# Rebuilding the opening of a macaron transformer layer: another order of weight products, loads, statistics and root computation

**Profiler page.** The page is one execution under the profiler, slowest core; times in us unless marked ns, Lnnn a source line. Parts: engine busy times, 40 slices in busy tenths (PEclk is TensorE's granted clock), DMA queues, the critical chain, the costliest instruction groups (busy, mean ns, idle before and its releaser), DMA issues.

```text
span 1664.2 us, 25252 instructions; the slowest of 8 cores (1655.0 to 1664.2 us)
## 1 busy us (share of the span) xinstructions
PE 1508.5 (91%) x7936; PEld 718.8 (43%) x7936; DVE 1159.8 (70%) x1874; ACT 980.8 (59%) x1263; POOL 321.6 (19%) x544
## 2 busy tenths in 40 slices
PE   3948699999999999999998899998899999899986
PEld 1424354454455445444443344444444444444433
DVE  0146677777777777777446778778777877877776
ACT  0324455555565565555557777766777776677742
POOL 3023222222222222222000011111111111111110
PEclk9989899999999999999999999999999999999988
DMA  9845333333332333331273033322333332223212
GB/s 154 207 70 143 99 114 127 127 127 127 127 108 95 127 127 103 108 119 53 102 196 108 14 114 127 126 74 93 113 115 114 127 127 76 96 108 115 89 64 89
DMA packets 35490, 185.16 MB, mean 111 GB/s; under 512 B 3360, under 2 KB 3360, under 8 KB 27168
## 3 DMA queue, kind: packets, MB, share of 16 engines
q1 hardware_dynamic: 27744, 168.88, 28.9%
q0 software_dynamic: 7616, 14.68, 5.9%
HBM read 114.34 MB, written 83.89 MB: 119 GB/s over the span
## 4 chain that ended last, share of the span: by engine, by line
PE 65%; ACT 14%; issue 9%; DVE 7%; DMA 3%; DVEq 2%; POOL 1%; ACTq 0%; POOLq 0%; SPq 0%
PE pp L276 35%; PE pp L269 25%; PE psT L282 4%; ACT rr L509 4%; ACT er L501 3%; ACT rr L502 2%; DVE tr L678 2%; DMA W<-A 2%; ACT tr L538 2%; DVEq L567 1%; DVE tr L697 1%; ACT rr L515 1%; DVE vb L666 1%; ACT L538 1%; DMA xr<-x 1%
## 5 line engine op out<-in xcount | busy, mean ns | idle before, releaser
L276 PE MATMUL pp<-u2f,W 128*128 128x512 bf16 x3072 | 696.7, 381 | 12.1 <-DVE tr L678 8.2
L269 PE MATMUL pp<-Mb,uf 128*128 128x512 bf16 x2048 | 470.2, 384 | 47.5 <-ACT uf L441 42.0
L276 PEld LDWEIGHTS pp<-u2f,W 128*128 128x128 bf16 x3072 | 295.0, 98 | 341.6 <-issue 20.1
L269 PEld LDWEIGHTS pp<-Mb,uf 128*128 128x128 bf16 x2048 | 201.4, 99 | 295.6 <-issue 61.7
L449 ACT ACTIVATE tr<-tr 128x1024 f32<-128x1024 f32 x64 | 67.7, 1057 | 337.6 <-DVE tr L591 337.6
L269 PE MATMUL pp<-W,vb 128*128 128x512 bf16 x1024 | 246.1, 396 | 14.4 <-DVE tr L697 12.9
L201 POOL TENSOR_SCALAR rs<-mv 128x1 f32<-128x1 f32 x128 | 43.5, 340 | 799.6 <-DVE mv L568 799.6
L565 DVE BATCH_NORM_STATS2 bst<-xr 128x6 f32<-128x512 f32 x192 | 131.7, 686 | 57.1 <-DMA xr<-x 55.4
L269 PEld LDWEIGHTS pp<-W,vb 128*128 128x128 bf16 x1024 | 102.6, 102 | 146.3 <-issue 41.2
L282 PE MATMUL psT<-ibf,u 128*128 128x128 bf16 x1536 | 119.1, 222 | 44.9 <-DVE uf L673 44.9
L608 DVE SCALAR_TENSOR_TENSOR er<-er,rr 128x512 f32<-128x512 f32 x128 | 88.1, 689 | 80.7 <-ACT rr L474 80.5
(11 more groups left out here) (49 smaller groups left out, 1562.5 us busy)
## 6 DMA issues: line engine op xcount, KB each, us to landing
xr<-x SPq DMA_DIRECT2D x16, 2048.0 KB, 12.6
y1sp<-xr SPq DMA_DIRECT2D x16, 2048.0 KB, 6.4
xr<-y1sp SPq DMA_DIRECT2D x16, 2048.0 KB, 10.2
out<-xr SPq DMA_DIRECT2D x64, 512.0 KB, 2.6
u2sp<-u2f SPq DMA_DIRECT2D x16, 1024.0 KB, 5.7
u2f<-u2sp SPq DMA_DIRECT2D x16, 1024.0 KB, 12.2
W<-A POOLq DMA_DIRECT2D x16, 256.0 KB, 29.5
W<-Wt POOLq DMA_DIRECT2D x8, 256.0 KB, 17.7
```

What stands on the lines that cost most here:

```text
L269: ins = t.matmul(out=pair[:, 512 * h: 512 * h + 512], lhsT=lhs[:, lcols(c): lcols(c) + 128], rhs=rhs[:, D * c + 512 * h: D * c + 512 * h + ...
L276: ins = t.matmul(out=bank, lhsT=w[:, D * d + 128 * c: D * d + 128 * c + 128], rhs=fm[:, TILE * d: TILE * d + TILE], start=(d == 0), stop=( ...
```

**Starting point.**

| core 7, the slowest | value |
|---|---|
| profiled execution: span of the slowest core | 1664.2 us |
| the run's own times, median of 3 | 1666.65 us |
| other cores' spans | 1655.0 to 1663.6 us |
| TensorE busy, 0 to 180 us | 110.7 us |
| TensorE busy / granted clock, 100 to 120 us | 10.33 us / 0.72 |
| TensorE busy / granted clock, 160 to 180 us | 9.02 us / 0.82 |
| TensorE busy / granted clock, 180 to 220 us | 38.04 us / 0.92 |
| TensorE / VectorE / ScalarE busy, 400 to 800 us | 400.0 / 303.5 / 224.6 us |
| DMA busy share, 20 to 40 / 55 to 60 / 80 to 100 us | 1.08 / 0.2 or less / 1.04 |
| one `bias1` / `resid1` on VectorE | 1.22 / 1.20 us |
| one `bn_stats` / `bn_aggr` on VectorE | 0.68 / 0.21 us |
| one `ffn1` of 16 matmuls, quick / slow clock | 3.61 / 5.94 us |
| Wk, Wv issued on GpSimd at | 64.69, 66.15 us |
| first matmul of K | 150.25 us |

**Computes.**

```python
def ffn(x):  return tanh(x @ W @ A1 @ A2 + bias)
x = x + 0.5 * ffn(layernorm(x))
u = layernorm(x)
Q, K, V = fmap(u @ Wq + bq), fmap(u @ Wk + bk), u @ Wv + bv     # fmap(t) = elu(t) + 1
KV, Ksum = sum_over_rows(K * V), sum_over_rows(K)               # per sequence of 2048 rows
x = x + gelu((Q * KV / (Q * Ksum + 1e-6)) @ Wo + bo)
x = x + 0.5 * ffn(layernorm(x))
```

**Patch.** P is now made by halves of Wt's columns: for each half, all eight 128-row blocks are accumulated at once in eight PSUM banks (`PB`, the three pairs and the two transpose banks) as the chunks arrive; ScalarE and VectorE evict alternate banks. The first four blocks of M are accumulated in the same way as the chunks of A2 arrive, the last four one after the other, each followed by one transpose of a normalized block of x. Tile 0 of x is loaded once A1 and the first half of Wt are there, `BF` behind it and `BO` behind tile 2. VectorE computes the statistics of eight blocks and normalizes six of them before its first `bias1`; the first blocks of `ffn1` rotate over three PSUM pairs instead of one. In both roots of the first phase GpSimd keeps only the power; adding epsilon and negating the mean go to VectorE (with a drain of VectorE's), the product of the two to ScalarE (`nb`). GpSimd issues Wk and Wv when all of P is multiplied, then does eight roots, then issues Wq when M is multiplied.

```diff
     def sync_program(s):
...
-        s.wait_ge(s_w1[NCH - 1], 32)
+        for c in range(NCH):
+            s.wait_ge(s_w1[0][c], 32)
         load_x(0)
-        s.wait_ge(s_a2[NCH - 1], 16)
+        s.dma_start(out=BF, in_=brow_d["bfn"].partition_broadcast(128)).then_inc(s_bf, 16)
+        for c in range(NCH):
+            s.wait_ge(s_a2[c], 16)
         load_x(1)
         load_x(2)
+        s.dma_start(out=BO, in_=brow_d["bo"].partition_broadcast(128)).then_inc(s_bo, 16)
...
     def gpsimd_program(g):
...
         for c in range(NCH):
-            load_chunk(W1, wt_d, c, s_w1[c])
-            load_chunk(W2, a1_d, c, s_w1[c])
+            load_chunk(W2, a1_d, c, s_w1[0][c])
+            load_chunk(W1, wt_d, c, s_w1[0][c], 0, 512)
+        for c in range(NCH):
+            load_chunk(W1, wt_d, c, s_w1[1][c], 512, D)
...
         def rstd_ln1(b):
...
-            g.tensor_scalar(out=r[:, 0:1], in0=m[:, 1:2], scalar1=1e-5, scalar2=None, op0=ALU.add)
-            g.drain()
             g.tensor_tensor(out=r[:, 1:2], in0=r[:, 0:1], in1=c_mhalf, op=ALU.pow).then_inc(g_r1, 1)
+
+        def rstd_ln2(b):
+            r = rs[2][b % 4]
+            g.wait_ge(v_s2, b + 1)
+            if b >= 4:
+                g.wait_ge(a_n2, b - 3)
+            g.tensor_tensor(out=r[:, 1:2], in0=r[:, 0:1], in1=c_mhalf, op=ALU.pow).then_inc(g_r2, 1)
...
-        rstd_ln1(0)
-        rstd_ln1(1)
-        g.wait_ge(p_pt, 8)
+        g.wait_ge(p_pt, 16)
         load(W1, wk_d, s_wk)
         load(W2, wv_d, s_wv)
-        for j in range(-7, NB):
-            if 0 <= j + 9 < NB:
+        for b in range(8):
+            rstd_ln1(b)
+        g.wait_ge(p_m, 8)
+        load(W3, wq_d, s_wq)
+        for j in range(-6, NB):
+            if 8 <= j + 9 < NB:
                 rstd_ln1(j + 9)
             if 0 <= j + 6 < NB:
-                rstd_act(j + 6, v_s2, a_n2, g_r2)
-            if j == -1:
-                g.wait_ge(p_m, 8)
-                load(W3, wq_d, s_wq)
+                rstd_ln2(j + 6)
...
     def tensor_program(t):
-        t.wait_ge(s_const, 96)
...
+        for h in range(2):
+            for c in range(NCH):
+                t.wait_ge(s_w1[h][c], 32 if h == 0 else 16)
+                for m in range(NCH):
...
+                    ins = t.matmul(out=PB[m], lhsT=W2[:, D * c + 128 * m: D * c + 128 * m + 128],
                                    rhs=W1[:, D * c + 512 * h: D * c + 512 * h + 512],
                                    start=(c == 0), stop=(c == NCH - 1))
...
         def k_chunk(k, c):
...
                 t.wait_ge(a_kr, n - 1)
+            else:
+                t.wait_ge(v_b1, 5 + n)
...
     def scalar_program(a):
...
         def norm2(b):
...
+            a.activation(out=nb[b % 4], in_=rs[2][b % 4][:, 2:3], func=AF.Copy,
+                         scale=rs[2][b % 4][:, 1:2]).then_inc(a_nb, 1)
+            a.wait_ge(a_nb, b + 1)
             a.activation(out=U[2 + b % 2], in_=XR[(b // 4) % 3][:, D * (b % 4): D * (b % 4) + D], func=AF.Identity,
-                         bias=rs[2][b % 4][:, 2:3], scale=rs[2][b % 4][:, 1:2]).then_inc(a_n2, 1)
+                         bias=nb[b % 4], scale=rs[2][b % 4][:, 1:2]).then_inc(a_n2, 1)
...
     def vector_program(v):
...
         def stats2(b):
...
+            moments(xrows(b), bst[1], mv[2][b % 4])
+            v.drain()
+            v.tensor_scalar(out=rs[2][b % 4][:, 2:3], in0=mv[2][b % 4][:, 0:1], scalar1=-1.0, scalar2=None, op0=ALU.mult)
+            v.tensor_scalar(out=rs[2][b % 4][:, 0:1], in0=mv[2][b % 4][:, 1:2], scalar1=1e-5, scalar2=None,
+                            op0=ALU.add).then_inc(v_s2, 1)
...
+        for b in range(4):
+            stats1(b)
+        for b in range(4):
+            norm1(b)
+        for m in range(4):
+            v.wait_ge(p_m, m + 1)
+            v.tensor_copy(out=Mb[:, D * m + 512: D * m + D], in_=PB[2 * m + 1]).then_inc(v_m, 1)
+        for b in range(4, 8):
+            stats1(b)
+        norm1(4)
+        norm1(5)
+        v.wait_ge(s_bf, 16)
+        v.wait_ge(s_bcol, 48)
+        bias1(0)
+        for b in range(5):
+            bias1(b + 1)
+            resid1(b)
+            stats2(b)
+            if b == 3:
+                norm1(6)
+        norm1(7)
+        stats1(8)
+        resid1(5)
+        stats2(5)
...
```

More of the change, by code:

```diff
@@ L64, in build_program @@
     rs = {n: [sb(f"rs{n}_{i}", 3) for i in range(4)] for n in (1, 2)}
+    nb = [sb(f"nb{i}", 1) for i in range(4)]
     c_mhalf, c_eps6 = sb("c_mhalf", 1), sb("c_eps6", 1)
@@ L68, in build_program @@
     psT = [nc.alloc_psum_tensor(f"psT{i}", [128, D], BF16).ap() for i in range(2)]
+    PB = [PP[i // 2][:, 512 * (i % 2): 512 * (i % 2) + 512] for i in range(6)] + [p.bitcast(F32) for p in psT]
     sem = nc.alloc_semaphore
-    s_const = sem("s_const")
-    s_w1 = [sem(f"s_w1_{c}") for c in range(NCH)]
+    s_ibf, s_bcol, s_bf, s_bo = sem("s_ibf"), sem("s_bcol"), sem("s_bf"), sem("s_bo")
+    s_w1 = [[sem(f"s_w1_{h}_{c}") for c in range(NCH)] for h in range(2)]
     s_a2 = [sem(f"s_a2_{c}") for c in range(NCH)]
@@ L84, in build_program @@
     p_q, p_t3, p_o, p_f2 = (sem(n) for n in ("p_q", "p_t3", "p_o", "p_f2"))
+    a_nb = sem("a_nb")
     a_pt, a_m, a_t1, a_th1, a_n2, a_t2, a_kr = (sem(n) for n in ("a_pt", "a_m", "a_t1", "a_th1", "a_n2", "a_t2", "a_kr"))
     a_q, a_ln, a_w, a_g, a_n3, a_th2 = (sem(n) for n in ("a_q", "a_ln", "a_w", "a_g", "a_n3", "a_th2"))
+    v_pt, v_m = sem("v_pt"), sem("v_m")
     v_const, v_s1, v_n1, v_b1, v_y1, v_s2, v_kv, v_sum = (
@@ L103, in build_program, with U1BUF, F1PAIR @@
     FPAIR = [PP[2], PP[1], PP[0], PP[2]]
+    def U1BUF(b):
+        return U[b] if b < 4 else U[b % 2]
+    def F1PAIR(b):
+        return PP[b % 3] if b < 7 else PP[0]
     def kbank(c):
@@ L111, in sync_program @@
     def sync_program(s):
-        s.dma_start(out=ibf, in_=ibf_d).then_inc(s_const, 16)
+        s.dma_start(out=ibf, in_=ibf_d).then_inc(s_ibf, 16)
         for n in ("bq", "bk", "bv"):
-            s.dma_start(out=bcol[n], in_=bcol_d[n]).then_inc(s_const, 16)
-        s.dma_start(out=BF, in_=brow_d["bfn"].partition_broadcast(128)).then_inc(s_const, 16)
-        s.dma_start(out=BO, in_=brow_d["bo"].partition_broadcast(128)).then_inc(s_const, 16)
+            s.dma_start(out=bcol[n], in_=bcol_d[n]).then_inc(s_bcol, 16)
         def load_x(k):
@@ L172, in gpsimd_program, with load_chunk @@
     def gpsimd_program(g):
-        def load_chunk(dst, src, c, done):
-            g.dma_start(out=dst[:, D * c: D * c + D], in_=src[128 * c: 128 * c + 128, :]).then_inc(done, 16)
+        def load_chunk(dst, src, c, done, lo=0, hi=D):
+            g.dma_start(out=dst[:, D * c + lo: D * c + hi], in_=src[128 * c: 128 * c + 128, lo:hi]).then_inc(done, 16)
         def load(dst, src, done):
@@ L187, in rstd_ln1 @@
         def rstd_ln1(b):
-            m, r = mv[1][b % 4], rs[1][b % 4]
+            r = rs[1][b % 4]
             g.wait_ge(v_s1, b + 1)
@@ L228, in tensor_program @@
     def tensor_program(t):
-        t.wait_ge(s_const, 96)
[L230 to L235, removed]
+        for h in range(2):
+            for c in range(NCH):
+                t.wait_ge(s_w1[h][c], 32 if h == 0 else 16)
+                for m in range(NCH):
+                    if h == 1 and c == 0:
+                        if m % 2 == 0:
+                            t.wait_ge(a_pt, m // 2 + 1)
+                        else:
+                            t.wait_ge(v_pt, m // 2 + 1)
+                    ins = t.matmul(out=PB[m], lhsT=W2[:, D * c + 128 * m: D * c + 128 * m + 128],
@@ L236, in tensor_program @@
                                    rhs=W1[:, D * c + 512 * h: D * c + 512 * h + 512],
                                    start=(c == 0), stop=(c == NCH - 1))
-                if c == NCH - 1:
[L239 to L264, removed]
+                    if c == NCH - 1:
+                        ins.then_inc(p_pt, 1)
@@ new lines, in m_matmul @@
+        def m_matmul(m, h, c, bank):
+            return t.matmul(out=bank, lhsT=Vb[c // 4][:, D * (c % 4) + 128 * m: D * (c % 4) + 128 * m + 128],
+                            rhs=W3[:, D * c + 512 * h: D * c + 512 * h + 512],
+                            start=(c == 0), stop=(c == NCH - 1))
+        for c in range(NCH):
+            t.wait_ge(s_a2[c], 16)
+            for m in range(4):
+                if c == 0:
+                    t.wait_ge(a_pt, 5 + m)
+                    t.wait_ge(v_pt, 5 + m)
+                for h in range(2):
+                    ins = m_matmul(m, h, c, PB[2 * m + h])
+                if c == NCH - 1:
+                    ins.then_inc(p_m, 1)
@@ L285, in ffn1 @@
         def ffn1(b):
-            if b == 0:
-                t.wait_ge(a_m, NCH)
-            else:
+            if b >= 7:
                 t.wait_ge(v_b1, b)
+            elif b >= 3:
+                t.wait_ge(v_b1, b - 2)
             t.wait_ge(a_t1, b + 1)
-            block_matmul(PP[0], UF[b % 4], lambda c: 128 * c, Mb).then_inc(p_f1, 1)
+            for h in range(2):
```

(102 more changed lines are left out.)

**Forecast.** TensorE sets the pace once in steady rhythm, so the gain must come from the opening: 163.5 - 100, taken with a few us of new waits as 60 us, for 1607 us, 8 in 10 between 1592 and 1627.

**After the run.** The kernel now needs 2.2% less time.

The changed kernel takes 1629.17 us (median; 1627.16 to 1629.25), the kernel before took 1666.45 us in the same comparison: a ratio of 0.9777, 95% interval 0.9763 to 0.9792, or 37 us less. The forecast was 1607 us with a range of 1592 to 1627, so the direction held and the size did not.

What follows compares the result with a forecast made beforehand.

Steps and rivals of the forecast that it cites:

- The drains hold GpSimd until its loads have landed: GpSimd's variance step ran at once, but its power behind a drain came 34.2 us late, when Wv landed.
- the rival by which the power itself would wait for the loads: GpSimd's power, not the drain, waits for loads now preceding every root: 1672 us; slower in all was given 0.03.
- The hold behind the load of Wq: Opening before: 21.9 us on GpSimd, costing TensorE 12.94 us standing plus some 4 us of low clock and idleness.
- the old steady rhythm: TensorE before, never idle between 400 and 800 us; undisturbed, it starts in effect at about 163.5 us.
- the added small operations: Small root operations added outside GpSimd: 0.3 us a block; no gain is given back while TensorE stays the limit.
- The product P, made by halves: New opening: second half product ends near 45 us, A2 lands near 57, other four blocks of M end near 72.
- Tile 1 of x lands about 70 us: New opening: tile 1 lands about 70 us; VectorE's statistics then put its first bias add at about 81.
- Each block then costs VectorE some 4.3 us: After the first bias add: 1.2 + 1.2 + 1.6 us and small ones per block, so K can start near 100.
- The sum, 163.5 - 100: Gain at the opening: old effective rhythm start 163.5 us against K's new start near 100 us.
- the forecast 60: Forecast gain in us: 163.5 - 100, taken with a few us of new waits as 60 us.

**Why the prediction was right in its direction and wrong in its size.**

The main cause of the 37 us is that GpSimd's drains, which waited for the weight loads that GpSimd itself had issued, left the path of the normalizations. With the roots changed alone and the old opening kept, the kernel took 1643.05 us against 1663.99, 21 us less; with the new opening and the old roots it took 1677.52, 14 us more than before. So the rebuilt opening is worth some 16 us (37 - 21), and only once the drains are gone. Which of its parts brings them was not tried apart; in the trace its first `ffn1` starts 10 us earlier (78.61 us, not 88.89).

The steps of the prediction, one by one:

- *The drains hold GpSimd until its loads have landed, and a power without one will not wait.* Right. In the changed kernel the first power ran at 50.19 us with Wv outstanding until 101.7 us; with the drains put back it came at 101.80 us. That answers the rival by which the power itself would wait for the loads (1672 us): it fell.
- *The hold behind the load of Wq costs TensorE about 17 us, so the old steady rhythm starts in effect at 163.5 us.* Nearly right: the fourth step's `ffn1` started at 195.56 us before, three steps of 11.25 us after an effective 161.8 us.
- *Once in its rhythm TensorE gives nothing back, in spite of the added small operations.* Right: the lead is 36.84 us at the fourth step and 36.83 us at the end of the first phase.
- *The product P, made by halves, is done near 45 us, A2 lands near 57, M ends near 72.* Near: P ended at 46.4 us, tile 1 of x, issued when A2 had landed, at 60.33, and the first `ffn1` started at 78.61 us. The last four blocks of M began only at 63.02 us, and the four transposes between them, which were not counted, added 1.8 us.
- *Tile 1 of x lands about 70 us and the first bias add comes at 81 us.* Mis-sized: 80.93 and 89.92 us. Wk and Wv were issued 12 to 13 us ahead of the tile and were on their way with it; it took 20.6 us. With these two loads behind it, it took 12.3 us, and the stretch from the first `ffn1` to the fourth step with K fell by 4.2 us (median of the eight cores). That Wv landed at 101.7 us and not near 93 cost nothing, since K came later still.
- *Each block then costs VectorE some 4.3 us, so K can start near 100 us.* This step failed: 19 us were forecast from the first bias add to K, and it took 38.8 (89.92 to 128.71 us). First the fourth `ffn1` stood until 99.04 us, since TensorE's next transpose waited for the second normalization of the first block, which follows the bias add through tanh, residual, statistics and root and ended 8.2 us after the bias add had started. Then the blocks came 8.56, 8.84 and 7.15 us apart, and K 5.1 us after the last. I took the busy time of the engine with the most work for the length of the step; the step was a ring over three engines in ScalarE's program order: `ffn1` 3.7 us, bias add 1.3, tanh 1.0, and only then the copy that lets the next `ffn1` start, 1.15, together the 7.15 us. The old opening ran in the same ring, 7.15 us a block, with one PSUM pair, which is why three pairs gave nothing from the fourth block on. With both copies put ahead of the tanh the blocks came 6.26 and 5.90 us apart. The first two steps were longer by 1.4 and 1.7 us since their `ffn1` ran at the low clock (5.02 and 5.30 us, not 3.61).
- *The sum, 163.5 - 100.* It set the old start of a step against the new start of K, which comes 5.1 us behind the step's start, and so was loose by that much; this error made the forecast gain smaller, not larger.

Of the 23 us between the forecast 60 and the measured 37, the late tile and the order on ScalarE, both cured in one kernel, gave back 7 by the ratios to the kernel before (0.9735 against 0.9777). The other 16 were not tried apart, and their cause stays open; that kernel's trace has a stand of 3.6 us ahead of the fourth `ffn1`, a block at the low clock, blocks 5.9 to 6.3 us apart and not 4.3, a new wait of 2.1 us in the second step with K, and an end of M that is still 5 us later than forecast.

**What to carry to other kernels.**

Before a change is credited with a better order of work, look for a drain on the engine that issues the loads: here it turned every load into a wait, and the same rebuilt opening lost 14 us with the drains and won 37 without. The length of a step that passes through several engines was here that of a ring of in-order waits (7.15 us), not that of the busiest engine (4.3): write the ring down, with each engine's program order, before adding buffers. And a load moved forward is moved in front of something; ask which transfer now shares its time.

**What the runs showed of the hardware.**

The operation behind a drain on GpSimd started 0.2 to 1.6 us after the last load that GpSimd had issued ahead of it had landed (before: 101.69 against 101.45 us behind Wv, 175.91 against 175.71 behind Wq; with the drains put back: 101.80 against 100.2 behind Wv), while an element-wise operation between the loads and the drain ran at once (48.78 us, 1.15 us after the issue of the last load had ended). The drain was not taken out by itself: the step in front of it left GpSimd with it.

Loads in another queue stretched a transfer: tile 1, in SyncE's queue, took 20.6 us next to Wk and Wv, which are in GpSimd's, and 12.3 us ahead of them. The Trainium skill, page "DMA: Bandwidth & Descriptors", section "Issuing engines are not separate DMA queues", says that loads issued by different engines run on the same 16 DMA engines and interleave; these two numbers agree.

A short stand was dearer than it looked: after stands of 2.65 to 9.1 us an `ffn1` took 5.02 to 6.57 us, though after others of 2.65 us 3.61 us. In the window from 80 to 100 us of the changed kernel, in which TensorE stood 9.1 us, the mean granted clock was 0.79, a mixture of 2.4 and 1.2 GHz. The Trainium skill, page "TensorE: Matmul & The Clock Gate", section "What's actually happening", names the same two levels and says that the lower one is what TensorE has after idling; the trace agrees where TensorE stood 9.1 us.
